# Second attention and last stage in one region: the barrier between them left out, one projection group moved ahead of the last denominator sums, last buffers in another order

### What is the reference?

```python
def _L1_xattn_ref(q, k, v, ...):                 # 16 heads of 32
    scores = jnp.einsum('bhqd,bhkd->bhqk', qh, kh) * scale
    attn = jax.nn.softmax(scores, axis=-1)
    out = jnp.einsum('bhqk,bhkd->bhqd', attn, vh)
    return concat @ Wo + bo
def _L1_ffn_ref(lhs, rhs):
    q_lhs = jnp.clip(jnp.round(lhs / lhs_scale), -INT8_MAX, INT8_MAX).astype(jnp.int8)
    q_rhs = jnp.clip(jnp.round(rhs / rhs_scale), -INT8_MAX, INT8_MAX).astype(jnp.int8)
    acc = jax.lax.dot_general(q_lhs, q_rhs, ...)
    return acc.astype(jnp.float32) * lhs_scale * rhs_scale
...
x = x + _L1_xattn_ref(_layernorm(x, axis=-1), ctx_512, ctx_512, ...)
x = x + _L1_ffn_ref(_layernorm(x, axis=-1), L1_ffn_rhs)
```

### What does the change do?

The attention's and the last stage's instructions are put into one `nc.Block()`, so that no engine waits for the others between them; only SyncE still waits for the attention's stores before it loads the last stage's inputs. On TensorE the first of the four groups of `project(0)` is put ahead of the denominator sums that are left at the end of the attention (`rest`), the other three behind them. In the last stage the small buffers and those of the layer norm are allocated ahead of `xn`, and x of chunks 1 to 3 behind `ya`.

```diff
+class Over:
+    def __init__(self, y_done, outputs, stored, denominators):
+        self.y_done, self.outputs, self.stored, self.denominators = y_done, outputs, stored, denominators
...
+    def all_stored(self, eng):
+        for sem, value in self.stored:
+            eng.wait_ge(sem, value)
+
+def region(nc, block):
+    return nullcontext(block) if block else nc.Block()
...
-def attention(nc, name, const, scr, ..., product=None, io=None, opening=None, lent=None):
+def attention(nc, name, const, scr, ..., product=None, io=None, opening=None, lent=None, block=None):
...
+        over = Over(y_done, outs(NC - 1), [(sem, 32 * len(range(k, stores(len(units) - 1), len(stored)))) for k, sem in enumerate(stored)], None)
...
-        with nc.Block() as block:
+        with region(nc, block) as block:
...
-                for k, sem in enumerate(stored):
-                    sp.wait_ge(sem, 32 * len(range(k, stores(len(units) - 1), len(stored))))
+                if not product:
+                    over.all_stored(sp)
...
                     values(i)
-                rest()
+                over.denominators = rest
+                if not product:
+                    rest()
...
+    return over
...
-def quantised_product(nc, io, scr, const, pre, out):
+def quantised_product(nc, io, scr, const, pre, out, ended, block):
...
-        pre_x = pre.x0
-        x = [pre_x] + [s.sb(f"x{c}", [P, TT, C], F32) for c in range(1, NX)]
+        top, inv, back = (s.sb(n, [P, TT], F32) for n in ("top", "inv", "back"))
+        scale = s.sb("scale", [P, 2, TT], F32)
+        layer_norm_buffers(s)
         xn = s.sb("xn", [P, 2, TT, C], F32)
         xq = s.sb("xq", [P, 2, TT, C], F16)
         xt = s.sb("xt", [P, 2, CT, P], F16)
         res = s.sb("res", [P, 2, TT, C], F32)
         ya = [pre.ya, [s.sb(f"ya{n}", [P, CT, CH], F16) for n in "hl"]]
-        top, inv, back = (s.sb(n, [P, TT], F32) for n in ("top", "inv", "back"))
-        scale = s.sb("scale", [P, 2, TT], F32)
-        layer_norm_buffers(s)
+        pre_x = pre.x0
+        x = [pre_x] + [s.sb(f"x{c}", [P, TT, C], F32) for c in range(1, NX)]
...
-        with nc.Block() as block:
+        with region(nc, block) as block:
...
+                ended.all_stored(sp)
                 load_y(1)
...
                         mm.then_inc(y_done, 1)
+                        if c == 0 and j == 0:
+                            ended.denominators()
...
-            attention(nc, "att1", ..., (), product, io)
-            quantised_product(nc, io, scr, const, product, out)
+            with nc.Block() as block:
+                over = attention(nc, "att1", ..., (), product, io, block=block)
+                quantised_product(nc, io, scr, const, product, out, over, block)
```

More of the change, by code:

```diff
@@ L1 @@
-from contextlib import ExitStack
+from contextlib import ExitStack, nullcontext
 import numpy as np
@@ L123, in clear_semaphores, with last_output @@
     Stage.used.clear()
+class Over:
+    def __init__(self, y_done, outputs, stored, denominators):
+        self.y_done, self.outputs, self.stored, self.denominators = y_done, outputs, stored, denominators
+    def last_output(self, eng):
+        eng.wait_ge(self.y_done, self.outputs)
+    def all_stored(self, eng):
[3 more added lines that the diff above has]
+    return nullcontext(block) if block else nc.Block()
 class Ring:
@@ L928, in shifts_of, with attention @@
         return self.source[3].rearrange("g b h (c n) -> (g b) c h n", n=CH)[bass.ds(n, 1)]
-def attention(nc, name, const, scr, units, loaded, slots, depth, pairs, pairs_last, spare=(), product=None, io=None, opening=None, lent=None):
+def attention(nc, name, const, scr, units, loaded, slots, depth, pairs, pairs_last, spare=(), product=None, io=None, opening=None, lent=None, block=None):
     with Stage(nc, name) as s:
@@ L2331, in two_layers @@
             product.place(segments[0])
-            attention(nc, "att1", const, scr, [(segments[(b * HG + g) % 2], g * B + b) for b in range(B) for g in range(HG)], [segments[0]], 2, 5,
-                      ((2, 3), (7, 8), (12, 13)), ((2, 3), (6, 7)), (), product, io)
-            quantised_product(nc, io, scr, const, product, out)
+            with nc.Block() as block:
+                over = attention(nc, "att1", const, scr, [(segments[(b * HG + g) % 2], g * B + b) for b in range(B) for g in range(HG)], [segments[0]], 2, 5,
+                          ((2, 3), (7, 8), (12, 13)), ((2, 3), (6, 7)), (), product, io, block=block)
+                quantised_product(nc, io, scr, const, product, out, over, block)
 _INS = ["x", "ctx_512"] + [f"L0_xattn_{n}" for n in ("Wk", "bk", "Wq", "bq", "Wv", "bv", "Wck", "bck", "Wcq", "bcq", "Wcv", "bcv", "Wp", "bp")] \
```

### What did one profiled run look like?

How to read it: one execution, slowest core, us unless ns; L and a number is a source line. 1 busy time by engine, 2 the same in 40 slices (tenths; PEclk the granted TensorE clock), 3 DMA queues, 4 the chain that set the end, 5 groups by cost and what they waited for, 6 DMA issues and landing times. The chain is left out here.

```text
span 2172.7 us, 49733 instructions
## 1 busy us (share of the span) xinstructions
PE 2043.0 (94%) x21372; PEld 862.2 (40%) x21372; DVE 1556.8 (72%) x1901; ACT 1392.7 (64%) x1660; POOL 359.8 (17%) x354
## 2 busy tenths in 40 slices
PE   8998999799999999999879999999699999999986
PEld 3444444243443443433334545454233333333332
DVE  5565654599898898899945333332389999999967
ACT  3233222799989989899733313131299999999825
POOL 3242332000000000002122121211013410000004
PEclk9999999899999999999979999999899999999988
DMA  5675364628557665586243101030277877778531
GB/s 197 212 273 193 112 178 137 143 56 179 112 117 158 131 133 128 120 179 156 46 120 114 59 20 59 21 83 20 63 158 171 185 167 163 163 168 176 137 126 78
DMA packets 170841, 283.02 MB, mean 130 GB/s; under 512 B 19113, under 2 KB 121969, under 8 KB 158450
## 3 DMA queue, kind: packets, MB, share of 16 engines
q1 hardware_dynamic: 158082, 188.50, 30.7%
q0 software_dynamic: 12528, 91.23, 21.0%
HBM read 116.89 MB, written 71.50 MB: 87 GB/s over the span
## 5 line engine op out<-in xcount | busy, mean ns | idle before, releaser
L1208 ACT ACTIVATE att_pt<-att_sc 128x1024 f32<-128x1024 f32 (+1 forms) x1216 | 1094.5, 1056 | 43.9 <-PE att_sc L1126 14.2
L1251 DVE TENSOR_TENSOR att_acc<-att_acc,att_pt 128x1024 f32<-128x1024 f32 (+2 forms) x752 | 838.7, 1174 | 94.6 <-ACT att_pt L1208 72.2
L1122 PE MATMUL att_sc<-const_shared_q,const_shared_k 97*32 97x512 f16 x4096 | 284.5, 384 | 23.5 <-PEq L548 17.2
L1122 PE MATMUL att_sc<-keys_ctx_q,keys_ctx_k 97*32 97x512 f16 x4096 | 280.9, 380 | 7.3 <-ACT att_pt L1208 7.0
L1140 PE MATMUL att_po<-att_pt,const_shared_v 128*32 128x512 f32 x2048 | 265.0, 593 | 0.0
L1140 PE MATMUL att_po<-att_pt,keys_ctx_v 128*32 128x512 f32 x2048 | 264.9, 593 | 0.0
L1220 POOL DMA_DIRECT2D att_pt<-att_pt x87 | 75.6, 869 | 1028.6 <-PE att_po L1140 1028.6
L1122 PEld LDWEIGHTS att_sc<-const_shared_q,const_shared_k 97*32 97x32 f16 x4096 | 98.7, 96 | 262.8 <-issue 133.7
L1122 PEld LDWEIGHTS att_sc<-keys_ctx_q,keys_ctx_k 97*32 97x32 f16 x4096 | 99.0, 95 | 242.9 <-issue 119.0
L1251 DVE TENSOR_TENSOR att_acc<-att_pt 128x1024 f32<-128x1024 f32 (+1 forms) x96 | 108.8, 1174 | 29.1 <-ACT att_pt L1208 25.8
L1790 DVE TENSOR_TENSOR ffn_htl<-ffn_h,ffn_hth 128x512 f16<-128x512 f32 x64 | 47.6, 748 | 97.1 <-POOL ffn_hth L1719 97.1
(11 more groups left out here) (291 smaller groups left out, 2885.8 us busy)
## 6 DMA issues: line engine op xcount, KB each, us to landing
att_pt<-att_pt POOLq DMA_DIRECT2D x87, 1024.0 KB, 8.2
VC<-ctx_v SPq DMA_DIRECT2D x16, 1024.0 KB, 4.5
KH<-ctx_kh SPq DMA_DIRECT2D x16, 512.0 KB, 3.0
KL<-ctx_kl SPq DMA_DIRECT2D x16, 512.0 KB, 4.1
const_xa<-in_x_dram SPq DMA_DIRECT2D x8, 1024.0 KB, 7.3
const_shared_v<-VC SPq DMA_DIRECT2D x8, 1024.0 KB, 8.3
keys_ctx_v<-VC SPq DMA_DIRECT2D x8, 1024.0 KB, 9.0
const_shared_k<-KH SPq DMA_DIRECT2D x16, 384.0 KB, 10.7
```

The costliest lines, as they stand in the source:

```text
L1122: mm = pe.matmul(sc[keys, 2 * (u % SLOTS) + h, cut:CH], seg.k[0:SK, kt // TT, head, kt % TT * P + band * D:kt % TT * P + (band + 1) * D], ...
L1208: act.activation(exps(i)[:, 2 * pair:2 * pair + 2, cut:CH], sc[:, 2 * (u % SLOTS):2 * (u % SLOTS) + 2, cut:CH], ACT.Exp, scale=EXP_SCALE). ...
L1251: dve.tensor_tensor(a[:, heads, cut:CH], other[:, heads, cut:CH], p[:, heads, cut:CH], ALU.add).then_inc(add_done, 1)
```

### What were the times without the change?

| | |
|---|---|
| Time, median of 3 runs | 2169.79 us (2168.64 to 2171.61) |
| The profiled execution's own time | 2175.53 us |
| Span of the profile | 2172.7 us |
| PE, DVE, ACT, POOL busy | 2043.0, 1556.8, 1392.7, 359.8 us |
| Last stage, from its first instruction to the span's end | 2073.8 to 2172.7 us |

### What was predicted before the run?

TensorE was taken to bound the hand-over from attention to last stage; 12.7 us off TensorE, limited by chunk 1's load to 10.5 us, about 10.3 at the end, gave 2159.4 us, range 2156.5 to 2162.5 us.

### Faster or slower?

| | before | changed |
|---|---|---|
| Time, median of 8 runs each | 2170.69 us (2166.73 to 2173.77) | 2162.54 us (2157.12 to 2165.84) |
| Span of the profile, and its execution's own time | 2172.7 us, 2175.53 us | 2154.7 us, 2157.12 us |

The account below looks back on a forecast made before the run.

Parts of the forecast that it names:

- The barrier bounds TensorE, and eight groups behind it set the time of the last stage: Hand-over from attention to last stage: TensorE bounds, with eight projection groups of 3.23 us in a row behind the barrier.
- One projection group fits into the wait for the last sums and delays nothing: TensorE's 4.01 us wait ahead of the last sums: without the barrier, a group of about 3.2 us fits without delay.
- Kept at its higher clock, the sums take about 1 us: Last denominator sums on TensorE: kept warm, they should take about 1 us, an estimate, against 1.91 us before.
- The forecast's own sum: TensorE: denominators start at 2064.8, three groups follow from about 2066.5, project(0) ends near 2076.5, not 2089.2; 12.7 us off.
- The second four groups can't start before chunk 1's load, which waits for the last stores: Load of YH and YL: issue near 2072.8, 0.4 us second issue, 5.4 us to landing; start near 2078.7, not 2089.2.
- VectorE is ahead, and the order of the buffers is free: Last stage: VectorE, from 2070 on, has its first residual done before it matters; the buffers' order was taken as free.
- Everything behind shifts by the same amount, about 10.3 us at the end: Behind the start of the second four groups: everything shifts equally, 10.5 us at that point and about 10.3 at the end.
- The way to the other side: TensorE stays at its lower clock, eight groups take 5.4 us each, second four end near 2106; 2174 us; slower 0.03.

### Why was the prediction nearly right?

The kernel became 8.15 us faster, 2162.54 us against 2170.69 us (5.9 to 11.5 us by the interval), and 8.4 us in a second comparison; 10.4 us against the 2169.79 us known at the time had been forecast, with a range that ended at 2162.5 us, so the measured time stands on its very end. The main cause is that TensorE no longer stands still and then works at its lower clock between the attention's last product and the last stage's projection. In the two traces it needs 28.35 us before and 17.2 us after from the last values product to the fifth projection group: the 7.40 us wait for the barrier is gone, the 4.01 us wait for the last sums is filled by a projection group, and the groups take 3.2 us each, where the first behind the barrier took 5.35 us. With the barrier gone and the sums in their old place the span behind ScalarE's copy of the attention's last output was 106.1 us; with the group ahead and the barrier kept it was 107.6 us; with both it was 100.4 us, against 111.8 us before. So in these traces, one of each kernel, the two parts are worth 5.7 and 4.2 us alone and 11.45 us together; the last 1.5 us come only with both. The medians fell by 6.5 us (4.3 to 9.1) without the barrier and by 3.7 us (1.5 to 5.4) with the group alone: each part counts, but that both together beat the missing barrier alone the medians don't show.

- **The barrier bounds TensorE, and eight groups behind it set the time of the last stage.** Right. The chain of before is those eight groups, though the first took 5.35 us and not 3.23 us like the others; ScalarE's next step moved forward by 11.2 us when the fifth group moved by 11.2 us.
- **One projection group fits into the wait for the last sums and delays nothing.** Right: the group took 3.3 us, TensorE then still waited 0.78 us, and the sums started 3.93 us behind the last output copy, against 3.92 us before.
- **Kept at its higher clock, the sums take about 1 us.** Right: 1.07 us and not 1.91 us. (The forecast's own sum lets the other three groups start as if they took 1.9 us; the wait for chunk 1 covers that.) With no barrier, a group in front whose result is thrown away, and all of the first projection behind the sums, the span behind the copy was 101.1 us: 0.8 us above the whole change and 5.0 us below the kernel without barrier and without that group. So between these traces 5.0 of the 5.75 us that the group's place brings are TensorE's clock, and little of it is the work moved. The Trainium skill ("TensorE: Matmul & The Clock Gate", "Part 1: The HAM clock gate") says that the engine runs at half rate by default and that activity lifts it; the traces agree, with a granted clock of 0.50 behind the 4.01 us wait and 1.00 where a group fills it. But the moment of the fall isn't fixed: with only the buffers reordered the sums behind a wait of 4.00 us still took 1.06 us, and the clock fell behind them; the first group behind the barrier then took 6.17 us.
- **The second four groups can't start before chunk 1's load, which waits for the last stores.** Right, and the sizes too. The load's issue was forecast 11.9 us behind the last output copy and came 11.7 us behind it; issue and landing were put at 5.8 us and took 5.35 us. With the load no longer behind those stores the fifth group started 15.7 us behind ScalarE's last output copy and not 17.1 us, and the span from that copy to the end fell by 1.2 us more, to 99.1 us.
- **VectorE is ahead, and the order of the buffers is free.** Right: VectorE had 1.8 us to spare at its first quantising step. With only the buffers reordered the time was 0.9995 of before (0.9986 to 1.0004).
- **Everything behind shifts by the same amount, about 10.3 us at the end.** In the traces it did, within 1.2 us: 11.45 us in one execution and 9.7 us in another; the median gained 8.15 and 8.4 us. The forecast took the wait for chunk 1 as idle time alone. In the first execution the wait was 2.39 us and the clock stayed up; in the other it was 2.53 us, the clock fell to 0.50 behind it, and the next group took 4.91 us and not 3.23 us, so the span behind the copy was 102.1 us and not 100.4 us. How often the clock falls there is not known from two traces.
- **The way to the other side: the lower clock stays for all eight groups, at 5.4 us each.** It didn't come: the clock fell for most of one group in one trace. Its price was too low, as the 5.35 us of before hold the clock's return; a group wholly at the lower clock took 6.2 us.

Why the median gained about 2 us less than forecast stays open. The fall behind the wait for chunk 1 can be a part of it, but not the whole: the kernel with the group thrown away has no such wait in its trace, its span behind the copy was 10.7 us shorter than before, and its median gained 8.0 us. With the load freed from the stores it was the other way, 12.7 us of span and 15.4 us of median. Eight traces of eight executions reach the copy between 2053.7 and 2060.9 us, though nothing ahead of it was changed, and the interval of the gain is 5.6 us wide. Whether the remainder is that scatter was not settled. That a merged region costs something ahead of the copy isn't shown either, nor ruled out; the three traces with the barrier reach the copy at 2055.5 to 2060.9 us and the five without it at 2053.7 to 2059.1 us.

### What carries over to other kernels?

- Ahead of a barrier, ask of each engine what its own next input is: here only SyncE's loads had to wait for stores, and TensorE stood 7.40 us with it, its next inputs already loaded. With the wait left on the one queue that needs it TensorE stood 2.4 to 2.5 us.
- A gap of 4 us on TensorE can cost time behind it too: filled with matmuls whose result was thrown away, it took 5.0 us off what followed (one trace of each kernel). Put independent groups into such a wait, ahead of what waits.
- When a barrier goes, look for the load that takes its place. Here it was one whose data earlier units of the attention had stored, and with the wait moved behind it the time was 2156.03 us.

### What did the hardware show beyond that?

- The time at the lower clock behind a gap differs much between executions of the same instructions: the first group behind the barrier took 5.35 us in one kernel, 5.45 us in another and 6.17 us in a third, and with the sums first and no barrier more than 8 us of unbroken work went by at a granted clock of 0.50 (0.50 in each of two stretches of 4 us).
- A wait of 2.53 us was followed by a fall to 0.50; one of 2.39 us was not, and one of 1.00 us was not either. Of the waits of 4 us, one saw the clock fall within it (no barrier, sums first), one as the sums began, which took 1.91 us (the kernel before), and one only behind sums of 1.06 us (buffers reordered). The Trainium skill ("TensorE: Matmul & The Clock Gate", "Part 1: The HAM clock gate") says that the number of slow matmuls of one kernel is not the same from run to run; the two traces of the changed kernel, with none and about eight behind the wait, agree.
